# Causal attention with 64-row score products in pairs, and the value products at the end of each step

## What was changed

Keys are laid out as queries are, two heads to a tile, and ScalarE writes them straight to `kT`. The key copies (`kst`, `keys_to`, `k_loaded`) and the zeroing of the unused rows go. Each score product takes the 64 rows of its head, the two heads of a pair in different row halves. The mask of a diagonal tile is added with 64-row products as well, two for each head. A step's order on TensorE was: maximum product, transposed scores of a pair, maximum product, transposed scores of the other pair, maximum product, values, maximum product; it becomes two maximum products, a transposed pair, two maximum products, a transposed pair, values. The bank rule stays.

```diff
-        qT, kT = [q_operand()], [k_operand()]
+        qT, kT = [q_operand()], [q_operand()]
...
-        def keys_to(sp, g, par, c):
-            sp.wait_ge(turn_read, 8 * g + 2 * c + 1)
-            cols = slice(512 * c, 512 * c + 512)
-            for b in range(2):
-                rows = slice(64 * b, 64 * b + 64)
-                sp.dma_start(kT[par][rows, b:HG:2, cols], kst[c % 2][rows, :, :]).then_inc(k_loaded[c], 16)
...
-                    steps(pool.memset(kT[par][64 * (1 - b):64 * (1 - b) + 64, b:HG:2, :], 0.0))
...
+                rows = [slice(64 * b, 64 * b + 64) for b in range(2)]
                 for b in range(2):
-                    o = st[a_][:, b, :]
-                    m = pe.matmul(o[:, off:512], kT[gpar][:, 2 * a_ + b, tok(j)],
-                                  qT[gpar][:, a_, 512 * c + off:512 * c + 512], start=True, stop=j < 4 * c)
-                    if j >= 4 * c:
-                        m = pe.matmul(o[:, off:off + 128], identb, mask_kq, start=False, stop=True)
+                    m = pe.matmul(st[a_][:, b, off:512], kT[gpar][rows[b], a_, tok(j)],
+                                  qT[gpar][rows[b], a_, 512 * c + off:512 * c + 512], start=True, stop=j < 4 * c)
+                if j >= 4 * c:
+                    for b in range(2):
+                        m = pe.matmul(st[a_][:, b, off:off + 64], eye64[rows[b], 64:192],
+                                      mask64[rows[b], 64:128], start=False, stop=False)
+                    for b in range(2):
+                        m = pe.matmul(st[a_][:, b, off:off + 128], eye64[rows[b], 0:128],
+                                      mask64[rows[b], 0:128], start=False, stop=True)
...
-                    pe.wait_ge(k_loaded[c], 32 * (g + 1))
...
-                pe.matmul(o[:, 0:n], qT[gpar][:, h // 2, tok(t)], kT[gpar][:, h, 512 * kc:512 * kc + n],
+                rows = slice(64 * (h % 2), 64 * (h % 2) + 64)
+                pe.matmul(o[:, 0:n], qT[gpar][rows, h // 2, tok(t)], kT[gpar][rows, h // 2, 512 * kc:512 * kc + n],
                           start=True, stop=True).then_inc(sq_done, 1)
...
-                units = iter(range(HG))
-                if gb is not None:
-                    scores(gb, pb, s, next(units))
                 for a_ in range(2):
+                    if gb is not None:
+                        scores(gb, pb, s, 2 * a_)
+                        scores(gb, pb, s, 2 * a_ + 1)
                     if ga is not None and s + 1 < NSTEP:
                         scores_t(ga, par, s + 1, a_)
                     elif ga is not None and gb is not None:
                         scores_t(gb, pb, 0, a_)
-                    if gb is not None:
-                        scores(gb, pb, s, next(units))
                 if ga is not None:
                     weigh(ga, par, s)
-                if gb is not None:
-                    scores(gb, pb, s, next(units))
```

More of the change, by code:

```diff
@@ L97 @@
 PACK_TILES = (16, 20, 24)
-CONSTS = dict(ident=128, mask_kq=128, mask_qk=128, before=128, ones=128, cos=NT * D, sin=NT * D,
+CONSTS = dict(ident=128, mask64=128, mask_qk=128, before=128, ones=128, eye64=192, cos=NT * D, sin=NT * D,
               upto=E0 * E0, iota=E0, tiles=NS)
@@ L155, in build @@
         upto = con["upto"].rearrange("p (a b) -> p a b", b=E0)
-        bcon = sb("bcon", [P, 5 * 128], BF16)
-        identb, mask_kq, mask_qk, beforeb, onesb = (bcon[:, 128 * i:128 * i + 128] for i in range(5))
+        bcon = sb("bcon", [P, 5 * 128 + 192], BF16)
+        identb, mask64, mask_qk, beforeb, onesb = (bcon[:, 128 * i:128 * i + 128] for i in range(5))
+        eye64 = bcon[:, 5 * 128:5 * 128 + 192]
         x = sb("x", [P, NT, C])
@@ L199, in q_operand @@
             return part(T).bitcast(BF16).rearrange("p (a t) -> p a t", a=2)
-        def k_operand():
-            return part(2 * T).bitcast(BF16).rearrange("p (h t) -> p h t", h=HG)
-        qT, kT = [q_operand()], [k_operand()]
+        qT, kT = [q_operand()], [q_operand()]
         halves = (big[:, at[0] - 2 * T:at[0] - T], big[:, at[0] - T:at[0]])
         ya_T = halves[0]
-        kst = [part(512).bitcast(BF16).rearrange("p (a t) -> p a t", a=2) for _ in range(2)]
         rest = part(NT * HG * D).rearrange("p (t h d) -> p t h d", h=HG, d=D)
@@ L213, in build @@
         qT.append(q_operand())
-        kT.append(k_operand())
+        kT.append(q_operand())
         vpad = [part(NT * HG * 32).rearrange("p (t h d) -> p t h d", h=HG, d=32) for _ in range(2)]
@@ L297, in build @@
         down_done, down_read = sem("down_done"), sem("down_read")
-        pads_zeroed = sem("pads_zeroed")
+        pads_set = sem("pads_set")
         vpad_set = sem("vpad_set")
@@ L302, in build @@
         turned, turn_read = sem("turned"), sem("turn_read")
-        k_loaded = [sem(f"k_loaded{c}") for c in range(NCH)]
         m_loaded = [sem(f"m_loaded{c}") for c in range(NCH)]
@@ L369, in sp_attention @@
             for s in range(*(part_ or (0, NSTEP))):
-                if ga is None and s == 0:
-                    keys_to(sp, gb, pb, 0)
-                if gb is not None:
[L373 to L376, removed]
+                if gb is not None and s in MAX_AT:
+                    max_to(sp, gb, pb, MAX_AT[s])
                 if ga is not None and s == MAX_LAST_AT:
                     max_to(sp, ga, par, NCH - 1)
-                if gt is not None and s in TURN_NEXT_AT and TURN_NEXT_AT[s][1] == "K":
-                    keys_to(sp, gt, 1 - pb, 0)
         def nxt(ga, par, gb):
@@ L458, in _ @@
                 fill(sp_attention, sp, l, "gather")
-            keys_to(sp, 1, 1, 0)
             bodies(sp, sp_attention, *L0)
@@ L515, in _ @@
                            zeros.unsqueeze(1).to_broadcast([P, NS, C])).then_inc(slots_zeroed, 16)
-            def zero_pad(par):
-                for b in range(2):
-                    steps.sync()
-                    steps(pool.memset(kT[par][64 * (1 - b):64 * (1 - b) + 64, b:HG:2, :], 0.0))
-                steps.sync()
             steps(pool.memset(qtok[:, :, :, MROW:OPR], 0.0))
@@ L527, in _ @@
             steps(pool.memset(ktok[:, :, :, MROW + 2:OPR], 0.0))
+            steps.sync()
+            pool.nop().then_inc(pads_set, 1)
             pool.wait_ge(slots_zeroed, 16)
@@ L533, in _ @@
                                             xn[:, t, :], None).then_inc(scattered, 16)
[L534 to L537, removed]
                 if l == LAYERS - 1:
@@ L548, in _ @@
             pool.wait_ge(down_done, NS * LAYERS)
-            zero_pad(1)
-            pool.nop().then_inc(pads_zeroed, 1)
             pool_v(pool, steps, 0, 0, GL)
@@ L938, in _ @@
                 if l == 1:
-                    pe.wait_ge(pads_zeroed, 1)
+                    pe.wait_ge(pads_set, 1)
                 for q in range(4):
@@ L948, in _ @@
             pe.wait_ge(w_in, 16 * 12)
-            pe.wait_ge(pads_zeroed, 2)
             attn_pe(pe, None, None, 0, 1, 0, -GL, (NSTEP, NSTEP))
@@ L994, in read_turn @@
                 view = misc[:, :].bitcast(BF16).rearrange("p (a t) -> p a t", a=2)
[L995 to L1000, removed]
+                to = kT if kind == "K" else qT
+                act.activation(to[gpar][:, :, 512 * c:512 * c + 512], view, ACT.Copy).then_inc(turn_read, 1)
             def read_max(g, c):
@@ L1314, in _ @@
             dve.wait_ge(consts_in, 16)
-            dve.tensor_copy(bcon[:, :], consts[:, 0:5 * 128]).then_inc(consts_cast, 1)
+            dve.tensor_copy(bcon[:, :], consts[:, 0:5 * 128 + 192]).then_inc(consts_cast, 1)
             steps(dve.memset(mask_row[:, 0:384], 0.0))
@@ L1568, in constants @@
     put("ident", np.eye(P))
-    put("mask_kq", np.where(r[:, None] > r[None, :], MASKED, 0.0))
+    half = r[:, None] % 64
+    put("mask64", np.where((r[None, :] < 64) | (half + 64 > r[None, :]), MASKED, 0.0))
+    put("eye64", np.arange(192)[None, :] == half + 64)
     put("mask_qk", np.where(r[None, :] > r[:, None], MASKED, 0.0))
```

## What the kernel has to compute

```python
scores = jnp.einsum('bhtd,bhsd->bhts', q, k) / jnp.sqrt(jnp.float32(D))
scores = jnp.where(causal[None, None], -jnp.inf, scores)
att = jax.nn.softmax(scores, axis=-1)
y = jnp.einsum('bhts,bhsd->bhtd', att, v)
```

## Where the time went without the edit

| what | value |
|---|---|
| median of 3 runs | 2107.76 us (2107.71 to 2107.86) |
| span of the profiled execution | 2106.3 us |
| TensorE products busy | 1854.3 us (88%) |
| VectorE busy | 1412.4 us (67%) |
| ScalarE busy | 1174.5 us (56%) |
| GpSimd busy | 306.0 us (15%) |

### Its profile

How to read it: one execution, slowest core, us unless ns; L and a number is a source line. 1 busy time by engine, 2 the same in 40 slices (tenths; PEclk the granted TensorE clock), 3 DMA queues, 4 the chain that set the end, 5 groups by cost and what they waited for, 6 DMA issues and landing times.

```text
span 2106.3 us, 35051 instructions
## 1 busy us (share of the span) xinstructions
PE 1854.3 (88%) x12756; PEld 917.1 (44%) x12756; DVE 1412.4 (67%) x3656; ACT 1174.5 (56%) x1589; POOL 306.0 (15%) x334
## 2 busy tenths in 40 slices
PE   4853968779699999997579999999999999999898
PEld 3753837549233333323223343434333433433355
DVE  4535374473788888802998888888888888881322
ACT  2321413214377677686326677767777777768643
POOL 3034031250420200000030313020202010000000
PEclk9876958769699999999789999999999999999899
DMA  6211212112100000000000000000000000001000
GB/s 261 61 43 45 62 37 66 48 36 64 31 11 12 12 11 12 1 1 1 16 11 12 6 17 6 17 7 12 11 11 11 11 12 6 17 1 35 1 1 20
DMA packets 55879, 55.61 MB, mean 26 GB/s; under 512 B 6192, under 2 KB 51632, under 8 KB 54304
## 3 DMA queue, kind: packets, MB, share of 16 engines
q1 hardware_dynamic: 51104, 42.96, 7.1%
q0 software_dynamic: 4608, 10.43, 1.6%
HBM read 24.99 MB, written 15.40 MB: 19 GB/s over the span
## 4 chain that ended last, share of the span: by engine, by line
PE 76%; DVE 10%; POOL 5%; issue 3%; ACT 3%; DMA 2%; DVEq 0%; SPq 0%; POOLq 0%; ACTq 0%
PE oacc L686 19%; PE st L652 16%; PE sq L672 14%; PE st L923 5%; PE sq L933 5%; PE st L829 3%; DVE mpart L1200 3%; PE misc L672 3%; POOL xs_dram L532 3%; PE misc L622 2%; PE st L655 2%; ACT xT L1020 2%; POOL xn L544 2%; PE sq L839 1%; PE oacc L872 1%
## 5 line engine op out<-in xcount | busy, mean ns | idle before, releaser
L1200 DVE TENSOR_REDUCE mpart<-sq 128x1 f32<-128x512 f32 x972 | 636.1, 686 | 119.1 <-PE sq L672 113.4
L672 PE MATMUL sq<-big 128*128 128x512 bf16 (+3 forms) x1548 | 557.8, 372 | 53.6 <-DVE mpart L1200 35.5
L1020 ACT ACTIVATE big<-st 128x1024 f32<-128x1024 f32 x480 | 430.6, 897 | 283.2 <-PE st L652 162.2
L652 PE MATMUL st<-big 128*128 128x512 bf16 (+3 forms) x1920 | 525.0, 350 | 8.6 <-ACT big L1020 3.4
L686 PE MATMUL oacc<-big 128*32 128x512 f32 (+3 forms) x1920 | 444.0, 541 | 0.0
L686 PE MATMUL oacc<-xT,big 128*32 128x512 f32 (+3 forms) x1920 | 444.0, 541 | 0.0
L1020 ACT ACTIVATE xT<-st 128x1024 f32<-128x1024 f32 x480 | 430.1, 896 | 0.5 <-PE st L655 0.5
L672 PEld LDWEIGHTS sq<-big 128*128 128x128 bf16 x1548 | 146.9, 98 | 461.4 <-DVE mpart L1200 306.4
L1196 DVE CUSTOM_DVE_ANT_0 consts<-sq,mask_row 128x384 bf16<-128x384 f32 (+3 forms) x576 | 267.8, 489 | 47.6 <-PE sq L672 42.2
L652 PEld LDWEIGHTS st<-big 128*128 128x128 bf16 x1920 | 176.2, 98 | 197.1 <-ACT big L1020 53.1
L1099 ACT ACTIVATE y<-st 128x512 f32<-128x512 f32 x124 | 74.1, 597 | 168.2 <-PE st L923 168.2
(11 more groups left out here) (203 smaller groups left out, 1715.6 us busy)
## 6 DMA issues: line engine op xcount, KB each, us to landing
big<-big SPq DMA_DIRECT2D x96, 128.0 KB, 2.5
big<-in_w SPq DMA_DIRECT2D x8, 1024.0 KB, 13.9
y<-xs_dram SPq DMA_DIRECT2D x28, 256.0 KB, 3.1
ys_dram<-big SPq DMA_DIRECT2D x28, 256.0 KB, 2.4
big<-big SPq DMA_DIRECT2D x192, 2.0 KB
xs_dram<-big POOLq DMA_DIRECT2D x1, 1984.0 KB, 13.6
big<-in_moe_w SPq DMA_DIRECT2D x1, 1728.0 KB, 7.9
x<-in_x SPq DMA_DIRECT2D x1, 1024.0 KB, 5.5
```

The source lines that it names most:

```text
L652: m = pe.matmul(o[:, off:512], kT[gpar][:, 2 * a_ + b, tok(j)], qT[gpar][:, a_, 512 * c + off:512 * c + 512], start=True, stop=j < 4 * c)
L672: pe.matmul(o[:, 0:n], qT[gpar][:, h // 2, tok(t)], kT[gpar][:, h, 512 * kc:512 * kc + n], start=True, stop=True).then_inc(sq_done, 1)
L1020: act.activation(probs[s % 2][a_][:, :, off:512], st[a_][:, :, off:512], ACT.Exp)\
L1200: dve.tensor_reduce(m, unit[:, 0:n], AX.X, ALU.max).then_inc(max_done, 1)
```

## A guess before measuring

The prediction took bank waits, with VectorE running dry behind the values, to bound the ten stretches: 16 x 0.6 + 3, some 12 us each, 120 us more, perhaps 20 given back; 2205 us, range 2115 to 2290.

## Measured

The edit cost 3.2% of the run time.

The changed kernel takes 2175.57 us (2175.11 to 2177.21, 4 runs) against 2107.81 us before in the same comparison: 1.0319 times as long, 95% interval 1.0304 to 1.0333, or 67.8 us more.

What follows compares the result with a forecast made beforehand.

Steps and rivals of the forecast that it cites:

- The direction: Whole kernel: slower, chance 0.76, as the new order lets VectorE run dry behind the value products.
- The mechanism: banks: Two-bank steps, 16 of 40: fourth product waits for the second's reduction, 3.5 us against 2.7 to 2.8; three banks stay 2.8.
- that term: Ten stretches with values and maxima together: 16 x 0.6 + 3, some 12 us more in each, 120 us.
- the risk: A TensorE that idles may also lose clock: 0.81 where it was busy 62 of 100 us; no time given.
- What the change gives back: Key copies, their waits and the zeroing that go, and tails without maxima: perhaps 20 us less.
- The other side: Bank waits hide, VectorE nearly without pause, each stretch falls some 13 us, ending near 1970 us; chance of faster 0.21.

## Afterwards

### Why the prediction was right, and where its sum was off

**The direction: right, and for the reason given.** The prediction said that the new order leaves VectorE dry: where a step has two banks for maximum products, the fourth product must wait for the second reduction, and the values (1.0 us) come only behind it, with nothing queued for VectorE to cover them. The new order of a step is the main cause of the measured 67.8 us. Putting the old order back, with the 64-row products kept, took the kernel from 2175.57 to 2068.65 us, below the 2107.8 of before; the new order alone, in the kernel before, took it to 2227.41 us. In the ten double passes the order is worth 104.4 us with 64-row products and 118.5 us with 128-row ones, and it overrides the 53.5 us that the 64-row products gain there under the old order. In the ten double passes of the kernel before, TensorE waited 6 us in all for VectorE ahead of the maximum products, in the changed kernel 196 us.

**The mechanism: banks, right, but wider than said.** With no third bank in any step the steps without transposes went from 2.70 to 3.30 us and the double passes grew by 99.2 us. A full-width two-bank step with transposes of queries or keys takes 3.36 us with the old order put back, 3.6 with only the fourth product behind the values, and 3.86 in the changed kernel. The fourth product's place alone is a part of it: with that product alone put back behind the values the ten double passes fell by 23.5 us, all in the two-bank steps; the whole old order takes off 104.4. Of these some 40 us are in steps that have a third bank (2.49 us in the old order, 2.70 in the new), where the prediction saw no loss from the order. With TensorE at 165.33 of 200 us and VectorE at 158.76, neither engine is full; each waits for the other through the two banks. The Trainium skill, page "TensorEngine Tiling (Array Packing)", section "PSUM Bottleneck", says that tiling speeds up TensorE but not the emptying of PSUM; the trace agrees: a reduction takes 683 ns on average in the changed kernel and 686 before.

**The size of that term: too large.** The prediction had 16 two-bank steps at 0.6 us more and 3 us for the narrow ones, some 12 us for each of ten double passes, 120 in all; they cost 50.9. The starts of the value blocks in all ten passes cut a double pass into its 40 steps, 16 with transposes behind the values and 24 without (means of the ten, us):

| kernel | 16 two-bank steps | other 24 steps |
|---|---|---|
| before | 49.5 | 60.8 |
| changed | 56.0 | 59.3 |
| before, new order | 58.1 | 63.9 |
| changed, old order | 49.7 | 55.3 |
| changed, fourth product behind the values | 53.6 | 59.4 |

The two-bank steps grew by 6.5 us, 0.4 each and not 0.6, and the others, which were to lose 3 us, got 1.5 shorter. The first part lies in the wait of the fourth product: the prediction let it start 2.0 us after the step began, with 0.66 us for each reduction and 0.23 to refill a bank, and came to 3.5 us for a step without its transposes. In the changed kernel it starts after 1.77 us (1521.23 to 1523.00), as reductions in a row follow 0.60 us apart and the refill comes 0.05 us behind the second; and a two-bank step without transposes took 3.30 us where the third bank was taken away. The 0.23 had been read in the kernel before, where TensorE shows no idle time in that step, so no wait for a bank can be read from it. The second part is that a three-bank step of full width, forecast to stay at 2.8, fell from 2.83 to 2.70. The new order put into the kernel before cost 118.5 us in the ten double passes, near the 120; in the changed kernel the 64-row products take 67.6 us of that back, in steps of both kinds, and the sum had no term for it.

The same table shows why the 64-row products gain nothing in two-bank steps even in the old order (49.5 and 49.7 us): with TensorE relieved, the two banks hold such a step of full width at 3.1 to 3.4 us, about what it took before. All that they gain there is in the other steps.

**What the prediction said of the clock: the risk was real, in another place.** It feared that a TensorE that idles in the double passes loses clock. There it stayed at 1.00. It was low where the second layer takes maxima alone: 0.52 against 0.81 in a 90 us window, and the stretch grew from 155.6 to 184.5 us. 64-row products put into that stretch of the kernel before, and nowhere else, gave 0.50 and 184.1 us: 28.5 us for the rows alone. A spell with little work took the clock to 0.50 in both kernels (TensorE busy 2.96 and 2.53 of 10 us); with 128-row products it was back at 1.00 from 1030 to 1040 us, with 64-row products it stayed at 0.50, although TensorE was busier in the 90 us than before (75.78 us against 58.13). So idling isn't what kept it down. At the half clock a pair of 64-row products took 0.61 us instead of 0.39; how much of the 28.5 us comes from that no run shows by itself. The Trainium skill, page "TensorE: Matmul & The Clock Gate", section "Part 1: The HAM clock gate", says that "the default state is throttled, and activity releases the throttle"; if a busy TensorE were enough, the clock would have risen here. In this case it did not: a run with added products in that stretch held TensorE busy for 70 of 70 us at 0.50. The measurement decides: the busy time that the profile shows does not tell the clock here. What in the 64-row products keeps it down, and what let it rise at last in that run, stays open.

**What the change gives back: nearly the size forecast, from one of its parts.** Some 20 us were expected from tails, copies and zeroing. The tails, values without maxima, fell from 145.3 to 132.8 us, 12.5 us, in every run with 64-row products in them and in either order. What the copies of keys and the zeroing gave was not measured by itself; the time up to the first read of value sums fell by 2.3 us, and all that stands outside the double passes, the tails and the lone pass by 1.0 us.

**The other side** was that the bank waits hide, VectorE runs nearly without pause, and the kernel ends near 1970 us. It didn't happen; even in the old order a double pass takes 105.0 us on average, 5.4 less than before and not 13, held at 3.36 us by the two banks in steps with transposes of queries or keys, and at 2.49 us by four reductions in a row in steps without.

**The sum** of what was measured: 50.9 + 28.9 - 12.5 - 1.0 for the rest = 66.3 us, and the spans differ by 66.4. The prediction came out near the time by some luck: one term that was too large (120 for 50.9) stood in for one that had no number (the 28.9 us of the lone pass, of which it said only that a clock may be lost).

### What to carry to other kernels

When an engine's work is cut, look at the chain that goes through the buffers it shares: count from the end of a reader to the refill, and put long work that needs no buffer (here 1.0 us of values) where the reader still has queued work, not behind the last product that waits for it. Change the width of products and their order apart: here the one gained 53.5 us in the double passes and the other lost 104.4. Look at the granted clock in every stretch where the form of the products changes, also in those that the change was not made for.

### What was not expected of the hardware

Two 64-row products in different row halves start together and their pair takes the time of one (0.39 us for x2 at 1521.23), as the change relied on; what was not expected is the clock. Products over 64 rows, alone in a stretch, ran at a granted clock of 0.50 to 0.52 where products over 128 rows had 0.81, with TensorE busy 75.75 of 90 us against 58.13; and when 128-row products were put between the 64-row ones, 70 us of an always busy TensorE went by at 0.50 before the clock rose to 1.00.
